# The neighbour product of the last stage on node rows, inside the pass of the last norm

### What is the reference?

```python
# last part of stage L2: the third convolution's sum over edges, then the residual
h = segment_sum((h @ W3)[row] * norm[:, None], col, n) + b3
x = x + h
# stage L3
h = maximum(layernorm(x), 0.0)
neigh = segment_sum(h[src], dst, n)
degs = segment_sum(ones, dst, n)
hk_neigh = neigh / maximum(degs, 1.0)[:, None]
x = x + relu(concatenate([h, hk_neigh], -1) @ W + b)   # W is 1024 x 512
```

### What does the change do?

The product of the neighbour rows with the lower half of W is taken ahead of the gather: each tile of the last norm pass, once its rows are normed and rectified, is transposed, split and multiplied by that half, and the product rows go to `table`. The edge pass goes. The last pass gathers the product rows by source node instead of by edge. The gathers of the last norm pass are issued three tiles ahead, not two; the rectified rows go through one buffer (`b_row`) in place of the two of `tb`. Semaphore names change with it, and a load of another weight early in the kernel gets a semaphore of its own.

```diff
@@ -1344,7 +1341,7 @@
 
         def wide_gather(pool, p_, t, n, end, col):
             if t >= 3:
-                pool.wait_ge(*at(p_ + ("kt" if p_ == "SE" else "ks"), t - 2))
+                pool.wait_ge(*at(p_ + "ks", t - 2))
             take(pool, rr[:, t % 3, :], table[0:end, :], col[:, t:t + 1]).then_inc(S(f"{p_}kg{t % 3}"), 16)
 
         def select(dve, p_, t):
@@ -1762,102 +1759,92 @@
 
         def last_norm_sync(sp):
             sp.wait_ge(*at("G3kow", NT))
-            sp.dma_start(raw[:, :, :], chunks(a[L3 + "W"][D:2 * D, :])).then_inc(S("SEwl"), 16)
+            sp.dma_start(raw[:, :, :], chunks(a[L3 + "W"][D:2 * D, :])).then_inc(S("G4wl"), 16)
+            for t in range(NT):
+                sp.wait_ge(*at("G4ktb", t + 1))
+                sp.dma_start(rows_of(table, t, GB), tb[:, t % 2, :]).then_inc(S(f"G4kput{t % 2}"), 16)
+                if t == 4:
+                    sp.wait_ge(*at("G4wlo", KC))
+                    sp.dma_start(raw[:, :, :], chunks(a[L3 + "W"][0:D, :])).then_inc(S("Fwl"), 16)
+            sp.wait_ge(*at("G4kt", NT))
             sp.dma_start(b_row[:, :], bcast(a[L3 + "b"])).then_inc(S("Fbrow"), 16)
-            for t in range(NT):
-                sp.wait_ge(*at("G4gh", t + 1))
-                sp.dma_start(rows_of(table, t, GB), tb[:, t % 2, :]).then_inc(S(f"G4kput{t % 2}"), 16)
-            sp.wait_ge(*at("SEwlo", KC))
-            sp.dma_start(raw[:, :, :], chunks(a[L3 + "W"][0:D, :])).then_inc(S("Fwl"), 16)
 
         def last_norm_pool(pool, is_crowded):
             landed(pool, "G3kput", NT, 2)
             spill_pool(pool, 6, GB, src_a, rr, is_crowded)
-            for t in range(-2, NT):
-                if t + 2 < NT:
-                    wide_gather(pool, "G4", t + 2, NT, GB, slot_src)
+            for t in range(-3, NT):
+                if t + 3 < NT:
+                    wide_gather(pool, "G4", t + 3, NT, GB, slot_src)
                 if t >= 0:
                     i = t % 2
                     ln_pow(pool, "G4pow_k", "G4ln_k", t, rs_k[:, t:t + 1], mv_k[:, i, 1:2])
                     ln_shift(pool, "G4pow_k", t, nb_k[:, t:t + 1], mv_k[:, i, 0:1], rs_k[:, t:t + 1])
 
+        def last_norm_h(act, t):
+            act.wait_ge(*at("G4pow_k", 2 * t + 2))
+            if t >= 1:
+                act.wait_ge(*at("G4kt", t))
+            nc.scalar.activation(b_row[:, :], kept[:, t, :], ACT.Relu, scale=rs_k[:, t:t + 1],
+                                 bias=nb_k[:, t:t + 1]).then_inc(S("G4gh"), 1)
+
         def last_norm_scalar(act):
-            split_raw(act, "SE", "G3kmm", NT, raw)
+            split_raw(act, "G4", "G3kmm", NT, raw)
             landed(act, "G3kput", NT, 2)
-            for t in range(NT):
-                act.wait_ge(*at("G4pow_k", 2 * t + 2))
-                if t >= 2:
-                    act.wait_ge(*at_dma("G4kput", t - 2, 2))
-                nc.scalar.activation(tb[:, t % 2, :], kept[:, t, :], ACT.Relu, scale=rs_k[:, t:t + 1],
-                                     bias=nb_k[:, t:t + 1]).then_inc(S("G4gh"), 1)
+            last_norm_h(act, 0)
+            for t in range(-1, NT + 1):
+                if t + 1 < NT:
+                    act.wait_ge(*at("G4kt", t + 2))
+                    split_z_hi(act, "G4", t + 1, tps[(t + 1) % 2][:, :], ACT.Copy)
+                if t + 2 < NT:
+                    last_norm_h(act, t + 2)
+                if t >= 1:
+                    n = t - 1
+                    act.wait_ge(*at("G4kmm", n + 1))
+                    if n >= 2:
+                        act.wait_ge(*at_dma("G4kput", n - 2, 2))
+                    nc.scalar.activation(tb[:, n % 2, :], acc[n % 4][:, :], ACT.Copy).then_inc(S("G4ktb"), 1)
 
         def last_norm_vector(dve, is_crowded):
             spill_vector(dve, 6, rr, sel, is_crowded)
             select(dve, "G4", 0)
             select(dve, "G4", 1)
-            split_lo(dve, "SE", w_hi, w_lo, raw, 0, KC)
-            for t in range(NT + 1):
-                if t < NT:
-                    mix(dve, "G4", t)
-                if t >= 1:
-                    n, i = t - 1, (t - 1) % 2
+            split_lo(dve, "G4", w_hi, w_lo, raw, 0, KC)
+            for t in range(-4, NT):
+                if 0 <= t + 1 < NT:
+                    split_z_lo(dve, "G4", t + 1, tps[(t + 1) % 2][:, :])
+                n, i = t + 4, t % 2
+                if n < NT:
+                    mix(dve, "G4", n)
+                if 2 <= n + 2 < NT:
+                    select(dve, "G4", n + 2)
+                if n < NT:
+                    dve.wait_ge(*at("G4kmix", n + 1))
+                    ln_stats(dve, "G4ln_k", n, st_k[:, i, :], kept[:, n, :])
                     if n >= 2:
                         dve.wait_ge(*at("G4pow_k", 2 * n - 2))
                     ln_moments(dve, "G4ln_k", n, st_k[:, i, :], mv_k[:, i, :])
-                if t + 2 < NT:
-                    select(dve, "G4", t + 2)
-                if t >= 1:
                     ln_eps(dve, "G4ln_k", n, mv_k[:, i, 1:2])
-                if t < NT:
-                    dve.wait_ge(*at("G4kmix", t + 1))
-                    ln_stats(dve, "G4ln_k", t, st_k[:, t % 2, :], kept[:, t, :])
+
+        def last_norm_turn(pe, t):
+            pe.wait_ge(*at("G4gh", t + 1))
+            if t >= 2:
+                pe.wait_ge(*at("G4kzlo", t - 1))
+            turn(pe, tps[t % 2], b_row).then_inc(S("G4kt"), 1)
 
         def last_norm_tensor(pe, is_crowded):
             spill_tensor(pe, 6, rr, sel, is_crowded)
+            for t in range(3):
+                summed(pe, "G4", t, "kmix")
+            last_norm_turn(pe, 0)
+            summed(pe, "G4", 3, "kmix")
+            pe.wait_ge(*at("G4wlo", KC))
             for t in range(NT):
-                summed(pe, "G4", t, "kmix")
-
-
-        def sage_edge_sync(sp):
-            for k in range(ET):
-                sp.wait_ge(*at("SEktb", k + 1))
-                sp.dma_start(rows_of(table, k, MSG), tb[:, k % 2, :]).then_inc(S(f"SEkput{k % 2}"), 16)
-
-        def sage_edge_pool(pool):
-            landed(pool, "G4kput", NT, 2)
-            for k in range(ET):
-                wide_gather(pool, "SE", k, ET, GB + NR, src_b)
-
-        def sage_edge_scalar(act):
-            landed(act, "G4kput", NT, 2)
-            for k in range(-1, ET + 1):
-                if k + 1 < ET:
-                    act.wait_ge(*at("SEkt", k + 2))
-                    split_z_hi(act, "SE", k + 1, tps[(k + 1) % 2][:, :], ACT.Copy)
-                if k >= 1:
-                    n = k - 1
-                    act.wait_ge(*at("SEkmm", n + 1))
-                    if n >= 2:
-                        act.wait_ge(*at_dma("SEkput", n - 2, 2))
-                    nc.scalar.activation(tb[:, n % 2, :], acc[n % 4][:, :], ACT.Copy).then_inc(S("SEktb"), 1)
-
-        def sage_edge_vector(dve):
-            for k in range(ET):
-                split_z_lo(dve, "SE", k, tps[k % 2][:, :])
-
-        def sage_edge_turn(pe, k):
-            pe.wait_ge(*at_dma("SEkg", k, 3))
-            if k >= 2:
-                pe.wait_ge(*at("SEkzlo", k - 1))
-            turn(pe, tps[k % 2], rr[:, k % 3, :]).then_inc(S("SEkt"), 1)
-
-        def sage_edge_tensor(pe):
-            pe.wait_ge(*at("SEwlo", KC))
-            sage_edge_turn(pe, 0)
-            for k in range(ET):
-                if k + 1 < ET:
-                    sage_edge_turn(pe, k + 1)
-                dense(pe, "SE", k, ("ktb",))
+                if t + 1 < NT:
+                    last_norm_turn(pe, t + 1)
+                dense(pe, "G4", t, ("ktb",))
+                if t + 4 < NT:
+                    summed(pe, "G4", t + 4, "kmix")
+
 
         def sage_node_sync(sp):
             for t in range(NT):
@@ -1867,10 +1854,10 @@
             landed(sp, "Foput", NT, 2)
 
         def sage_node_pool(pool, is_crowded):
-            landed(pool, "SEkput", ET, 2)
-            spill_pool(pool, 7, GA, edge_row, rr, is_crowded)
+            landed(pool, "G4kput", NT, 2)
+            spill_pool(pool, 7, GB + NR, src_b, rr, is_crowded)
             for t in range(NT):
-                wide_gather(pool, "F", t, NT, GA, slot_edge)
+                wide_gather(pool, "F", t, NT, GB + NR, slot_src_b)
 
         def sage_h(act, t):
             if t >= 2:
@@ -1879,7 +1866,7 @@
                                  bias=nb_k[:, t:t + 1]).then_inc(S("Fgh"), 1)
 
         def sage_node_scalar(act):
-            split_raw(act, "F", "SEkmm", ET, raw)
+            split_raw(act, "F", "G4kmm", NT, raw)
             act.wait_ge(*at("Fwlo", KC))
             sage_h(act, 0)
             for t in range(-1, NT - 1):
...
```

More of the change, by code:

```diff
@@ L279, in build @@
         for w_, n_ in (("W1", WC), ("W2", KC), ("W3b", KC), ("W3a", KC), ("W4", KC)):
-            if w_ == "W1":
-                plan(w_, "wide_wl", 32)
+            if w_ in ("W1", "W4"):
+                plan(w_, "wide_wl", 32 if w_ == "W1" else 16)
             else:
@@ L290, in build @@
             plan(w_, "wlo", KC)
-        for w_ in ("G1", "G2", "G3", "SE", "F"):
```

(13 more changed lines are left out.)

### What did one profiled run look like?

The page is one execution under the profiler, slowest core; times in us unless marked ns, Lnnn a source line. Parts: engine busy times, 40 slices in busy tenths (PEclk is TensorE's granted clock), DMA queues, the critical chain, the costliest instruction groups (busy, mean ns, idle before and its releaser), DMA issues.

```text
span 4257.3 us, 50240 instructions
## 1 busy us (share of the span) xinstructions
PE 3749.3 (88%) x16481; PEld 2775.7 (65%) x16481; DVE 2728.3 (64%) x5366; ACT 1999.3 (47%) x3200; POOL 1507.9 (35%) x1787
## 2 busy tenths in 40 slices
PE   5899977999999977898799889999999964469999
PEld 4677765777777743785487468867767731137777
DVE  6655645999999957546744877755556643322776
ACT  3566664556556645445544667632222221123332
POOL 3342104656556534004300522222245544432222
PEclk8999988999999999999999999999999975569999
DMA  6133323222222255122122246633345532234222
GB/s 106 56 112 106 92 73 101 87 87 87 87 89 91 80 151 171 75 97 87 57 97 103 74 152 221 216 105 98 99 141 161 165 119 93 91 124 141 98 97 93
DMA packets 282997, 466.52 MB, mean 110 GB/s; under 512 B 84970, under 2 KB 84970, under 8 KB 282738
## 3 DMA queue, kind: packets, MB, share of 16 engines
q1 hardware_dynamic: 221298, 349.85, 25.0%
q0 software_dynamic: 61440, 113.43, 10.2%
HBM read 298.20 MB, written 248.79 MB: 128 GB/s over the span
## 4 chain that ended last, share of the span: by engine, by line
PE 72%; DMA 11%; issue 6%; DVE 5%; ACT 4%; POOL 2%; POOLq 0%; SPq 0%; DVEq 0%; ACTq 0%
PE acc L613 16%; PE acc L615 16%; PE acc L614 16%; DMA rr<-table,slot_src 9%; PE yps L1362 9%; PE tps L620 6%; PE acc L1310 2%; DMA w_raw<-in_L_gnn_W 1%; PE yps L620 1%; PE acc L620 1%; PE acc L790 1%; PE acc L792 1%; PE acc L791 1%; PE yps L829 1%; ACT e_buf L892 1%
## 5 line engine op out<-in xcount | busy, mean ns | idle before, releaser
L1362 PE MATMUL yps<-rr,sel 128*128 128x512 f32 x1106 | 679.6, 701 | 304.8 <-DMA rr<-table,slot_src 282.5
L613 PE MATMUL acc<-w_hi,kz_lo 128*128 128x512 f32 x2056 | 840.4, 409 | 29.7 <-DVE kz_lo L1379 27.8
L615 PE MATMUL acc<-w_hi,kz_hi 128*128 128x512 f32 x2056 | 809.1, 394 | 0.0
L614 PE MATMUL acc<-w_lo,kz_hi 128*128 128x512 f32 x2056 | 804.3, 391 | 0.0
L605 POOL DMA_INDIRECT rr<-table,slot_src x395 | 409.3, 1036 | 955.1 <-issue 558.1
L1369 DVE SCALAR_TENSOR_TENSOR kept<-yps,dinv,kept 128x512 f32<-128x512 f32 x474 | 355.6, 750 | 573.2 <-PE yps L1362 571.4
L1384 ACT ACTIVATE kz_hi<-tps 128x512 fp32r<-128x512 f32 x356 | 212.6, 598 | 847.4 <-PE tps L620 847.4
L1362 PEld LDWEIGHTS yps<-rr,sel 128*128 128x128 f32 x1106 | 203.5, 210 | 498.1 <-DMA rr<-table,slot_src 456.8
L613 PEld LDWEIGHTS acc<-w_hi,kz_lo 128*128 128x128 f32 x2056 | 389.4, 189 | 100.3 <-issue 27.4
L615 PEld LDWEIGHTS acc<-w_hi,kz_hi 128*128 128x128 f32 x2056 | 388.1, 189 | 87.0
L614 PEld LDWEIGHTS acc<-w_lo,kz_hi 128*128 128x128 f32 x2056 | 390.5, 190 | 72.3 <-issue 0.2
(11 more groups left out here) (242 smaller groups left out, 8269.9 us busy)
## 6 DMA issues: line engine op xcount, KB each, us to landing
table<-tb SPq DMA_DIRECT2D x356, 256.0 KB, 3.2
table<-kept SPq DMA_DIRECT2D x158, 256.0 KB, 2.0
x_d<-y_buf SPq DMA_DIRECT2D x79, 256.0 KB, 3.4
table<-tb_buf SPq DMA_DIRECT2D x79, 256.0 KB, 3.5
kept<-table SPq DMA_DIRECT2D x79, 256.0 KB, 3.9
rr<-x_d SPq DMA_DIRECT2D x79, 256.0 KB, 2.9
x_d<-kept SPq DMA_DIRECT2D x79, 256.0 KB, 3.2
x_in<-x_d SPq DMA_DIRECT2D x79, 256.0 KB, 2.9
```

The source lines that it names most:

```text
L613: pe.matmul(y, lo[:, cs], wh[:, w_at + c, :], start=open_ and c == 0, stop=False)
L614: pe.matmul(y, hi[:, cs], wl[:, w_at + c, :], start=False, stop=False)
L615: last = pe.matmul(y, hi[:, cs], wh[:, w_at + c, :], start=False, stop=close and c == KC - 1)
L1362: pe.matmul(yps[t % 2][:, :], sel[:, t % 2, :], rr[:, t % 3, :], start=True, stop=True)\
```

### How fast was the old version?

| what | value |
|---|---|
| median of three runs | 4255.72 us |
| the profiled execution's own time | 4258.97 us |
| span of its profile | 4257.3 us |
| TensorE matmul busy (PE) | 3749.3 us, 88% of the span |
| VectorE busy (DVE) | 2728.3 us, 64% |
| ScalarE busy (ACT) | 1999.3 us, 47% |
| GpSimd busy (POOL) | 1507.9 us, 35% |
| gather of source rows, issue on GpSimd | 395 issues, mean 1036 ns |
| low half of a split, VectorE | mean 692 ns |

### What did the forecast say?

Old norm pass bound by gathers waiting for rr slots, new one by TensorE: 75 tiles of 4.06 us and four of 3.2 end near 3780, not 3921; 4256 - 141 = 4115 us, range 4098 to 4140.

### Did it help?

The kernel now needs 3.4% less time.

The changed kernel takes 4111.06 us, the median of four runs (4106.63 to 4114.23), against 4256.25 us for the kernel before beside it: a ratio of 0.9659, with a 95% interval of 0.9647 to 0.9671. That is 145 us less; 141 us were forecast.

The account below looks back on a forecast made before the run.

Parts of the forecast that it names:

- what leaves the path: Edge pass, between norm and last pass: 40 tiles at 3.2 us with its refill go; 141 us saved in all.
- What bounds the new pass: New norm pass: a tile holds on TensorE what a second-product-stage tile holds, 4.06 us; VectorE about 2.8 us, under that.
- The feared loop: New norm pass: sum-to-h-buffer loop closes every tile, 6.3 us rather than 4.06, total about 4280; slower given 0.03.
- Why the old pass was slow: Old last norm pass, 4.3 us a tile: each tile waits for its gather, which waits for a free rr slot.
- The idle half of TensorE's time in the old norm pass: Old norm pass: TensorE busy 24 of 50 us at clock 0.50, so 79 products, transposes and splits can move in.
- Three tiles ahead: New norm pass: gathers three ahead, about two tiles between a row's statistics and transposes, so neither chain should set the pace.
- Sizes: Pass ends: edge pass's last product some 3 us after its last transposes, near 3921; new norm pass's near 3780.
- The last pass: Last pass, after the norm pass: keeps its work and its 4.06 us.

### Why was the prediction right, and where its reading was not?

The time fell because the edge pass, 40 tiles of products between the norm pass and the last pass, left the path, while its products went into the norm pass (gather, sum, row norm), which took no longer for them than it had before. The kernel went from 4256 to 4111 us, 145 us less, where 141 were forecast. With the edge pass left out and no product put anywhere else, the norm pass untouched, it took 4124 us, 133 us less than before. That kernel needed 347.3 us from the norm pass's first gather to the last pass's first product, and the changed kernel, with all the products, 337.8.

The forecast had the two things that set this time: what leaves the path, and what bounds the new pass. One step of it was wrong, the reason why the old norm pass was slow. That reason did not enter the sum, which took the pass's length from the trace, so it cost the forecast nothing; for that pass the number owes this to luck and not to its reading.

- **What bounds the new pass: right.** It was said that a new tile holds the work of a tile of the second product stage (four transposes, twelve product matmuls, one sum) and would take TensorE's 4.06 us, as in that earlier stage. The trace has 4.06 us, with TensorE busy 50 of 50 us at a granted clock of 1.00. With four of the twelve matmuls left out, a tile took 3.14 us and the kernel 4038 us, 73 less; so it is TensorE that sets the pace.
- **The feared loop: it does not close.** The way to end slower was a tile of 6.3 us, set by sum, mix, statistics, power and one buffer of rectified rows. Even with four of the twelve matmuls left out the chain kept up, at 3.14 us a tile with TensorE busy 50 of 50 us.
- **Why the old pass was slow: wrong.** It was said that each tile waits for its gather, "which waits for a free slot of rr", the ring of three buffers for gathered rows. The slot was free: in one turn of the trace, the sum that read it last ended at 3602.93 us, and the gather started at 3611.26, 8.3 us later. The gather waited in GpSimd's queue behind the power and shift of an earlier tile, which waited for VectorE, which did the mix of the next tile first and so waited for the next sum: 8.60 us for two tiles. With the gathers issued three tiles ahead and nothing else changed, the kernel took 4150 us, 107 us less than before, with its edge pass in place. The Trainium skill (PSUM — Partial Sum Buffer, section Engine vs sequencer instructions) calls the queues of ScalarE, VectorE and GpSimd "strict FIFO"; the trace agrees, since the gather, its slot long free, starts only 0.45 us after the shift ends.
- **The idle half of TensorE's time in the old norm pass as room for the products: right for the pass as it stood, misleading as a price.** The products fitted below 4.3 us a tile, and so looked free. With neither the edge pass nor the products, and three tiles ahead, the kernel took 4021 us (4265 before, on that chip). From the norm pass's first gather to the last pass's first product that run needed 240.8 us, and the changed kernel 337.8: the moved products cost 97 us where they stand. The whole is then 137.1 us of edge pass and 107.7 us of loop saved, and 97.0 us of products put back: 147.8 us, against 146.5 in the traces. In the edge pass the same job had cost 137 us for 40 tiles, its start included; 79 tiles cost 97. By an estimate from the traces, a tile without products takes 2.87 us (8.60 for three), of which its sum needs 0.86 at the full clock, so 2.0 of the 3.2 us of a product fall into the rest.
- **Three tiles ahead: not needed in the changed kernel.** The forecast gave it as a reason why the gathers would keep up. With two tiles ahead the changed kernel took 4113 us, 2 us more, which is within the noise (ratio 0.9664, 0.9648 to 0.9680, against 0.9659). By the code, the order on VectorE had already opened the old loop: the statistics of a tile are finished before the next mix, so that a gather hangs on a sum three tiles back, not two, and three tiles on TensorE are 12.2 us. That this order was needed is not shown. No run puts the old order into the changed kernel, and with a sum of 0.86 us in place of 2.09 the old turn would itself be some 7.4 us (8.60 - 2.09 + 0.86, an estimate), 3.7 a tile, already below 4.06.
- **Sizes: two small slips, both of some 3 us.** The end of the edge pass was put 3 us after its last transposes, near 3921 us in the trace of the kernel before; but two products of 2.8 us follow those, since a tile is transposed one ahead, and the chain has the next step only at 3923.82. The new pass was to take 333 us (3446.7 to 3780; the forecast's own terms add up to 332) and took 330.6 (3448.48 to 3779.06). Together they are the difference between 141 us forecast and 146.5 us in the traces.
- **The last pass: right.** Gathering by source rather than by edge changed nothing: 326.3 us from its first product to the end of the span, before and after.

The Trainium skill (Perfetto Trace Analysis, section Optimization Strategy) says that where the most-contended engine changes over time, interleaving such regimes may help. The traces agree, with a caveat on its size: interleaving the edge pass's products with the norm pass gave 145 us against the kernel as it stood, but 39 us (4150 - 4111) against a norm pass whose loop had first been loosened.

### What carries over to other kernels?

Where all engines of a pass are half idle, look for a loop: write down one turn of it from the chain of waits and count the tiles in it before anything is moved into the idle time. Here 8.60 us for two tiles became 8.60 us for three by one more gather in flight. In this kernel a gather that shared GpSimd's queue with compute waited for that compute's inputs, though its buffer was free. The size of a wait does not price it: GpSimd waited 142 us for VectorE in the old norm pass and 130 us in the changed kernel with two tiles ahead, where TensorE was full and the wait cost nothing that could be told. And price moved work against the repaired pass as well as the present one: the products were free against the norm pass as it stood and cost 97 us against the one with its loop loosened.

### What did the hardware show that was not expected?

TensorE's granted clock did not rise to the higher level when the loop was loosened: with the gathers issued three tiles ahead and nothing else changed, TensorE was busy 34.77 of 50 us, up from 24.03, at a granted clock of 0.53 (busy time by stretch of that run):

```profile
3600.00:3650.00 50.00, 34.77 (x35) 8.79 (x36) 29.82 (x90) 14.04 (x18) 33.35 (x53) 0.53 0.42 139
```

That is mostly the lower of the two levels, 1.2 GHz. There the two matmuls of a sum took 2.09 us in the chain of waits, and 0.86 us in the changed kernel's full pass at 1.00, 2.4 GHz; the timelines, in which neighbouring matmuls overlap, have 2.08 and 1.02 us. So TensorE's busy share is inflated here: the sums that filled 34.77 of 50 us (35 matmuls) would fill some 15 to 18 us at the higher level (35 x 0.43 or 35 x 0.51), an estimate from these rows. The room for products was larger than the 24 busy microseconds of 50 had made it look.
